# Experts taken in the order of their full blocks, their parts made by ScalarE and VectorE inside the loop; token rows laid by partition in DRAM

**Trace summary.** The page is one execution under the profiler, slowest core; times in us unless marked ns, Lnnn a source line. Parts: engine busy times, 40 slices in busy tenths (PEclk is TensorE's granted clock), DMA queues, the critical chain, the costliest instruction groups (busy, mean ns, idle before and its releaser), DMA issues.

```text
span 663.6 us, 17785 instructions
## 1 busy us (share of the span) xinstructions
PE 558.4 (84%) x5890; PEld 475.0 (72%) x5890; DVE 523.6 (79%) x1524; ACT 365.2 (55%) x680; POOL 397.4 (60%) x459
## 2 busy tenths in 40 slices
PE   5989885669687799999999999952787667999997
PEld 5867764658586699999999999942565543566665
DVE  5898989599989866666766666526999597999996
ACT  2388991134463344444444444422568937999995
POOL 1054776999999887588888833340011024887655
PEclk9875656779799899999999999995999987999999
DMA  8999731564335148698888958739793200011112
GB/s 328 370 363 416 257 125 43 125 149 82 113 89 129 25 124 179 78 107 99 108 100 103 99 67 69 121 37 316 267 330 112 65 1 1 18 41 42 41 46 75
DMA packets 103166, 87.23 MB, mean 131 GB/s; under 512 B 55075, under 2 KB 94883, under 8 KB 102054
## 3 DMA queue, kind: packets, MB, share of 16 engines
q1 hardware_dynamic: 89782, 68.27, 36.9%
q0 software_dynamic: 13296, 17.83, 17.4%
HBM read 44.35 MB, written 32.41 MB: 116 GB/s over the span
## 4 chain that ended last, share of the span: by engine, by line
PE 51%; DVE 21%; issue 7%; ACT 5%; DMA 2%; SPq 2%; DVEq 1%; ACTq 0%; POOLq 0%
PE banks L812 22%; PE banks L825 12%; PE banks L1858 4%; PE banks L1834 4%; PE banks L1837 2%; DVE hidden_T_low L1232 2%; PE banks L1848 2%; DMA expert_rows_in<-rows_of_tokens 1%; PE banks L1774 1%; PE banks L1767 1%; DVE hidden_T L1226 1%; DVE ffn_amax L2095 1%; ACT hidden_ffn L1727 1%; DVE w_of_block L1218 1%; PE banks L1759 1%
## 5 line engine op out<-in xcount | busy, mean ns | idle before, releaser
L812 PE MATMUL banks<-z_turned,w_of_block 128*128 128x128 f16 x3408 | 206.6, 222 | 5.7 <-DMA z_turned<-z_rows 4.7
L812 PEld LDWEIGHTS banks<-z_turned,w_of_block 128*128 128x128 f16 x3408 | 200.7, 99 | 9.2 <-DVE w_of_block L1218 5.4
L605 POOL DMA_INDIRECT rows_of_tokens<-x_rows,row_tokens x71 | 118.2, 1665 | 60.3 <-ACT x_rows L697 40.4
L825 PE MATMUL banks<-w_parts,hidden_T_high 128*128 x568 | 100.6, 279 | 23.9 <-DVE hidden_T_low L1232 23.7
L688 ACT ACTIVATE hidden_T_high<-hidden_T 128x512 f16<-128x512 f32 x71 | 44.8, 630 | 136.6 <-DVE hidden_T L1226 131.5
L583 POOL DMA_INDIRECT z_rows<-z_parts,places_in_regions x64 | 74.7, 1167 | 69.9 <-DVE z_parts L1030 40.9
L1226 DVE SCALAR_TENSOR_TENSOR hidden_T<-banks,blk_scales,silu_T 128x512 f32<-128x512 f32 x71 | 53.2, 749 | 79.4 <-PE banks L812 76.3
L1218 DVE COPY w_of_block<-w_parts 128x4096 f16 x71 | 91.2, 1284 | 2.9 <-issue 2.9
L681 ACT ACTIVATE silu_T<-banks,blk_scales 128x512 f32<-128x512 f32 x71 | 48.6, 685 | 60.3 <-PE banks L812 60.3
L825 PE MATMUL banks<-w_parts,hidden_T_low 128*128 x284 | 79.1, 279 | 0.0
L825 PEld LDWEIGHTS banks<-w_parts,hidden_T_high 128*128 128x128 f16 x568 | 54.1, 99 | 34.6 <-issue 27.1
(11 more groups left out here) (283 smaller groups left out, 1216.8 us busy)
## 6 DMA issues: line engine op xcount, KB each, us to landing
w_of_block<-in_ctx_and_x_turned SPq DMA_DIRECT2D x16, 512.0 KB, 5.7
w_parts<-in_w SPq DMA_DIRECT2D x7, 1024.0 KB, 8.4
x_rows<-in_x SPq DMA_DIRECT2D x8, 512.0 KB, 7.0
rows_of_tokens<-x_rows SPq DMA_DIRECT2D x8, 512.0 KB, 4.2
rows_of_tokens<-zero_rows SPq DMA_DIRECT2D x8, 512.0 KB, 3.6
w_last_in<-in_ctx_rows SPq DMA_DIRECT2D x32, 128.0 KB, 3.2
x_rows<-rows_of_tokens SPq DMA_DIRECT2D x8, 512.0 KB, 5.4
expert_rows_in<-rows_of_tokens SPq DMA_DIRECT2D x32, 128.0 KB, 5.1
```

Source lines behind the costliest of these rows:

```text
L605: pool.indirect_dma_start(token_rows[:, :], bass.IndirectOffsetOnAxis(ap=dest[:, j:j + 1], axis=0), X1[:, j % T, :], None, compute_op=ALU. ...
L812: mm = pe.matmul(PS[:, 1 + half + 2 * u, hc * P:(hc + 1) * P], win[:, u, wp, c, at:at + P], zturn[:, j % ZB, k, :], start=(n == 0), stop=( ...
L825: mm = pe.matmul(PS[:, 6 + u, 0:D], gg[:, u, c * P:(c + 1) * P], W3[:, e, wp, c, :].rearrange("p a d -> p (a d)"), start=(n == 0), stop=(n ...
```

**Starting point.**

| | us |
|---|---|
| median of 3 runs | 666.26 (666.19 to 666.51) |
| the profiled execution | 665.4 |
| its span, first to last instruction | 663.6 |
| attention of layer 0, to the first up product | 120.5 |
| expert loop, to the last down product | 320 |
| layer 1 | 222 |

**Task.**

```python
x = x + _L0_xattn_ref(_layernorm(x, axis=-1), ctx_1024)
x = x + _L0_ffn_ref(_layernorm(x, axis=-1), w12, w3, gate_w)      # 8 experts, top 2
x = x + _L1_xattn_ref(_layernorm(x, axis=-1), ctx_1024, ctx_1024, mask)
x = x + _L1_ffn_ref(_layernorm(x, axis=-1), w1, b1, w2, b2)
...
h12 = jnp.einsum('btd,ehd->bteh', x, w12)
hidden = jax.nn.silu(h12[..., :H]) * h12[..., H:]
expert_out = jnp.einsum('bteh,edh->bted', hidden, w3)
y = jnp.sum(total_probs[..., None] * expert_out, axis=-2)
```

**Patch.**

- **Experts by rank.** Once 20 tiles are routed, the table sorts the experts by their count of full blocks, most first, and blocks go in that order. Rank k's experts start at block 4k + 1 or later. The table carries slots instead of expert numbers: there are nine slots for eight experts, expert e is loaded raw into slot e, and the parts of rank k are written to the slot that rank k - 1's raw weights left (rank 0 to the ninth). The engines read these slots into registers.
- **Parts by ScalarE and VectorE.** GpSimd's `prepare` is gone. Rank 0's parts are made in the last steps of the attention stage, rank 1's high parts there too; the rest stands in the expert loop, `high_w` at blocks 4k - 5 and 4k - 4, `low_w` at 4k - 4 to 4k - 2. `hold` waits on the count of low parts. The scales of all experts are made at once, at step 26, and the table starts at step 27 (before: 29).
- **Scatters.** GpSimd scatters all 32 tiles in a row; the last six tiles' rows are made at blocks 13 to 18 (before: 8 to 13). Its hand-outs use eight semaphores of their own (before: the fourteen of the scatters).
- **DRAM rows by partition.** Token (tile t, partition p) has row p x 32 + t instead of t x 128 + p, so four tiles of a partition are 4 KB in one piece.
- **Layer 1.** `load_rows` loads four tiles at once and the contexts come in pairs, into the place of `z_parts`.

```diff
-        GROUPS = ((0, PRE), (PRE, E))
-        total_step = {14: 0, 27: 1}
-        high_step = {16: (0, 0), 18: (0, 1), 20: (1, 0), 21: (1, 1), 24: (2, 0), 25: (2, 1)}
-        low_step = {18: (0, 0), 19: (0, 1), 20: (0, 2), 22: (1, 0), 23: (1, 1), 24: (1, 2), 26: (2, 0), 27: (2, 1), 28: (2, 2)}
-        TABLE_STEP = 29
...
...
+        TOTAL_STEP = 25
+        TABLE_STEP = 27
+        high_step = {28: (0, 0), 29: (0, 1), 30: (1, 0)}
+        low_step = {29: (0, 0), 30: (0, 1), 31: (0, 2)}
+        high_at = {4 * k - 5 + kind: (k, kind) for k in range(2, E) for kind in range(2)}
+        low_at = {4 * k - 4 + n: (k, n) for k in range(1, E) for n in range(3)}
...
-            def prepare(e):
-
-                pool.wait_ge(w_in[e], 32)
-                ch = Chain(pool, w_steps, 18 * (e - PRE))
...
-                        ch.link(pool.tensor_tensor(raw[:, cols], raw[:, cols], wsc[:, kind, e:e + 1].broadcast_to([P, H]), ALU.mult))
-                        ch.link(pool.tensor_copy(high[:, cols], raw[:, cols]))
-                        ch.link(pool.tensor_tensor(low[:, cols], raw[:, cols], high[:, cols], ALU.subtract))
...
-            for e in range(PRE, E):
-                prepare(e)
-            for t in range(SOON, T):
+            for t in range(T):
                 scatter(t)
...
+            def high_w(k, kind):
+
+                after(act, w_low, 3 * k - (2, 0)[kind] if k else 0)
+                a.activation(part(kind, to[k], 0), raw(kind, own_slot[k]), ACT.Copy,
+                             scale=by_rank[:, 7 + kind, k:k + 1]).then_inc(w_high, 1)
...
+            def low_w(k, n):
+                dve.wait_ge(w_high, 2 * k + 1 + n // 2)
+                after(dve, w_low, 3 * k - (1, 1, 0)[n] if k else 0)
...
+                if j in low_at:
+                    low_w(*low_at[j])
...
-                dve.wait_ge(w_ready, (e[j % READ] & (E - 1)) + 1)
+                dve.wait_ge(w_low, 3 * min(E, max(j - 1, 0) // 4 + 1))
...
+                    ch.post(v.tensor_tensor(every, hot_rank[:, :, :].unsqueeze(2).broadcast_to([P, E, 7, E]),
+                                            facts[:, :, :].unsqueeze(1).broadcast_to([P, E, 7, E]), ALU.mult))
...
-                by_token = token_rows[PAD:, :].rearrange("(n t p) d -> p n t d", n=2, p=P)
+                by_token = token_rows[PAD:, :].rearrange("(n p t) d -> p n t d", n=2, p=P)
...
-                    sp.dma_start(rows[:, t % RB, :], by_token[:, 1, t, :]).then_inc(r_in[t % R], 16)
+                    k = Q * g % RB
+                    sp.dma_start(rows[:, k:k + Q, :], by_token[:, 1, Q * g:Q * g + Q, :]).then_inc(r_in[k // Q], 16)
```

More of the change, by code:

```diff
@@ L319, in layer0 @@
         own_j = sb("block_of_partition", [P, 1])
-        own = sb("values_of_block", [P, 5])
+        own = sb("values_of_block", [P, 6])
         taken = sb("blocks_taken", [P, E])
+        facts = sb("facts_of_experts", [P, 7, E])
+        by_rank = sb("facts_by_rank", [P, 9, E + 1])
+        hot_rank = sb("rank_one_hot", [P, E, E])
+        order = sb("slots_by_rank", [P, 2 * E], I32)
         y = work[:, 0:Q * (D + E)].rearrange("p (u d) -> p u d", u=Q)
@@ L367, in layer0 @@
         told_got, weighed = sem("told_got"), sem("rows_weighed")
-        moved_out = scattered
-        w_ready, w_steps = sem("moe_experts_ready"), sem("moe_w_steps")
+        handed = [sem(f"rows_handed{k}") for k in range(HANDED)]
+        all_handed = sem("all_rows_handed")
         SCALE = 13
+        FIRST_LINKS, SECOND_LINKS = 17, 14
         SET_UP = 10
@@ L445, in part3, with raw, part, slots_by_rank @@
-        def part3(e, part):
-            return part_w3(W3, e, part)
+        def raw(kind, at):
+            return raw_of((W12, W3)[kind], at)
+        def part(kind, at, which):
+            return part_of((W12, W3)[kind], at, which)
+        def slots_by_rank(eng):
+            _, found = nc.values_load_multi_w_load_instructions(
+                order[0:1, :], engines=(eng,), min_val=0, max_val=E,
+                skip_runtime_bounds_check_because="numbers of experts, or of the slot beside theirs")
+            return [bass.ds(n, 1) for n in found[E:]], [bass.ds(n, 1) for n in found[0:E]]
@@ L628, in gpsimd @@
                 hand_out(j)
-            for j in range(NB - ZP, NB):
-                pool.wait_ge(moved_out[j % ZP], moved(j))
-            pool.sem_inc(w_ready, 1)
+            for j in range(NB - HANDED, NB):
+                pool.wait_ge(handed[j % HANDED], moved(j))
+            pool.sem_inc(all_handed, 1)
         def scalar(act):
@@ L1167, in block_tables @@
+                ch.post(v.tensor_scalar(by_rank[:, 0, :], by_rank[:, 2, :], float(REGION), None, ALU.mult))
+                if not again:
+                    ch.post(v.tensor_copy(order[:, :].rearrange("p (c k) -> p c k", c=2), by_rank[:, 1:3, 0:E]))
+                    assert ch.n == ORDERED, ch.n
                 yield
@@ L1432, in layer1 @@
         b3_made = sem("b1_parts")
-        c_in = [sem(f"c1_in{k}") for k in range(R)]
-        r_in = [sem(f"rows_in{k}") for k in range(R)]
+        r_in = [sem(f"rows_in{k}") for k in range(RB // Q)]
         w_in = [sem("w1_in"), sem("w2_in")]
```

357 lines of the change are left out of this document (173 added, 184 removed).

**After the run.** Run time went down by 2.5%.

The changed kernel takes 648.0 us (median of 10 runs, 645.83 to 649.81), the kernel before 665.59 (10 runs, 661.88 to 666.51): ratio 0.9747, 95% interval 0.9727 to 0.9767. That is 17.6 us less; 22.5 less was forecast.

The account below looks back on a forecast made before the run. Early blocks were taken as bound by VectorE, stretched while GpSimd computes, later ones by TensorE. Terms -4.7 - 16.3 - 1.5 = -22.5 us took 665.4 to 642.9, by the median 643.8; range 630 to 660.

Parts of the forecast that it names:

- What bounds the early blocks: Blocks 0 to 17: while GpSimd computes, VectorE's small and large instructions stretch and TensorE waits; 32.1 us lost.
- Up to the first up product: Attention stage and table: -3.9 us in tiles 16 to 27, then +1.1 and -1.9; together -4.7 (-9 to +1).
- Blocks 0 to 27: Early expert loop: 32.1 us of loss go, 15.8 come in their place; -16.3 us (-29 to +11.8).
- block 1's wait and low parts of blocks 0 to 6: Expert loop: 1.5 us left of block 1's wait for told columns, 3.2 us by which blocks 0 to 6 overrun.
- weighing: Expert loop: weighing eight blocks' rows falls on blocks 6, 14 and 22, each with a low part; +3.3 us.
- exponential's table: Expert loop: the exponential's table load stays; of VectorE's 3.06 us wait behind it 2.0 are kept.
- high parts: Expert loop, ScalarE: w12 high parts delay the next silu and hidden rows, +5.0 us; w3 parts +0.8.
- The start of layer 1: Layer 1's first loads: one issue instead of four and larger pieces, partly hidden; -1.5 us (-3 to 0).
- The layout: Layer 1's first 1 MB of loads: 3.0 us with 1 KB pieces, 2.5 with larger ones; half a microsecond.
- Low parts on the path: Rival, expert loop: TensorE's down product waits for each low part, blocks gain only 3.4 us; 656.7 us; chance 0.2.
- Nothing hidden: Rival, expert loop: all 43.9 us of high and low parts come out on the path; 671.9 us; chance 0.07.
- TensorE throughout: Rival: TensorE sets the pace everywhere, -29 us in the blocks and -9 ahead of them; 625 us; chance 0.1.

Follow-up runs that it names:

- prepare_short: The kernel before, with GpSimd's 90 instructions for five experts' parts cut to 8 of 512 columns: 634.9 us, ratio 0.9547.
- gpsimd_work: The changed kernel with 48 computing instructions on GpSimd, on scratch nobody reads, after its twentieth scatter: 670.44 us, ratio 1.0077.
- old_layout: The changed kernel with the tokens' rows in DRAM laid tile by tile as before (pieces of 1 KB): 647.7 us, ratio 0.9726.
- low_short: The changed kernel with VectorE's 21 low parts in the expert loop cut to 8 columns each: 634.12 us, ratio 0.9536.
- the two short runs: low_short, and the changed kernel with ScalarE's twelve high parts in the expert loop cut to 8 columns each: 634.12 and 636.21 us.
- rows_first: The changed kernel with SyncE issuing layer 1's loads of token rows ahead of the paired contexts: 643.28 us, ratio 0.9670.
- all_three: The changed kernel with rows_first's order, high parts in three pieces behind the silu, low parts behind the hidden rows' low part: 629.61 us, ratio 0.9476.

**Why the prediction came out as it did.**

**What bounds the early blocks** was named rightly: prepare_short and gpsimd_work show it from both sides. That VectorE's instructions "both stretch", small and large, was too broad: the hidden rows never did (743 ns on the mean in the early blocks before, 750 after).

**Up to the first up product**: -6.4 for -4.7, inside the range, but its parts were not. Tiles 16 to 27 took 34.6 us by the masks (56.56 to 91.18, for the earlier trace rows), 1.4 less and not 3.9; from tile 27 to the first up product it was 22.9 for 26.7, 3.7 less and not 0.8; and 1.3 came ahead of tile 16. Why the eleven tiles did not come down to the 32.1 us that TensorE needs was not tried. That the weights would come last there held (the wait of 2.38 us above). In the runs with the same attention stage the first up product lies between 112.5 and 116.2 us, so one execution says this to within some 2 us.

**Blocks 0 to 27**: the loss went down by 11.4, not by 16.3. The term that failed is the 15.8 us of what comes in the place of the old loss; it measured 21.3, and 18.9 in old_layout. The blocks two behind a high part, priced at 5.8 us, lost 9.9. By low_short high parts alone cost about 2.6, so it is not their own delay that was put too low: the low parts in the same blocks were taken as hidden, and the sum had no term for the two together. By its own items:

| item | forecast | measured |
|---|---|---|
| block 1's wait and low parts of blocks 0 to 6 (blocks 1 to 4) | 1.5 + 3.2 | 5.0 |
| weighing (blocks 7, 8, 15, 16, 23, 24) | 3.3 | 3.1 |
| exponential's table (block 11) | 2.0 | 2.0 |
| high parts (two blocks behind each: 5, 6, 9, 10, 13, 14, 17, 18, 21, 22, 25, 26) | 5.0 + 0.8 | 9.9 |
| others (12, 19, 20, 27, 28) | 0 | 1.3 |

The split is by blocks, and blocks 5 and 6, which hold low parts of the first item too, stand with the high parts (2.0 us). The high parts were priced by the delay of the silu alone, and the low parts as covered by the block's 3.99 us alone. Where both fall on one block neither cover is left, which the two short runs show. Of the 5.0 us, 1.7 are block 2 of this execution (rows_first's had it too): TensorE's granted clock was 0.92 on the mean in 120 to 130 us and 0.91 in the next ten, and an up product took 3.59 us instead of 2.84; in old_layout the same block lost 0.16.

**The start of layer 1**: -1.5 was forecast and +3.8 came; this step had the wrong sign. The start itself gained 0.2 us: from the down product of block 69 to ScalarE's first rows of layer 1 it is 439.18 - 418.75 = 20.4 us, 20.6 before. One issue in place of four was saved, but VectorE's first sum now waits for four tiles' rows, not for one. And "loads that come sooner gain nothing" did not ask which loads come later: the pairs of contexts were costed at nothing, without a list of what stands in SyncE's queue behind a wait that gets longer. rows_first shows the order as the cause.

**The layout** was given half a microsecond for larger pieces, and the time shows none of it. The 358 GB/s that the prediction took from the Trainium skill ("DMA: Bandwidth & Descriptors", section "Bandwidth") are there a core's share when both cores of a pair stream, beside 425 GB/s measured for a large load with the other core idle. The rates of this program on one core (417 before, 411 and 390 after) lie between the two, so they do not speak against the Trainium skill, and the prediction set the wrong one of its figures against the row. What it drew from 358, that longer rows bring next to nothing here, was nearer than the row.

**The rivals.** Low parts on the path (656.7) was half of the truth: they are on the path, but they cost most where the silu is late too. Nothing hidden did not come; of some 44 us of added work 14 to 16.5 came out on the path. TensorE throughout (625) is what all_three nearly reaches, by another order of the same work.

**The sum** fell inside its range with two of its steps off by some 5 us each, the early blocks and layer 1. A part of that was made up by 1.7 us more than forecast up to the first up product, whose own terms were wrong, and by 0.8 us behind it that nobody had forecast; that was luck.

**What to carry to other kernels.**

Before work is moved to an engine that is "idle", see from the trace which of its instructions would run beside another engine's SBUF work, and compare the durations of the same instruction with and without it: here 48 instructions on GpSimd cost the kernel 22 us. Work that is put into a block belongs behind what the bounding engine waits for, and two such pieces on two engines must be added up along one block, not each against its own engine's free time. And when a load is made larger or made to wait for two things, list what stands behind it in its queue.

**What was not expected of the hardware.**

- The prediction did not tell GpSimd's reading from its writing. Writing alone stretched VectorE's 16-bit copies from 1.23 to 1.65 us, nearly as much as the reading work did (1.69), while the low hidden parts, with two SBUF operands, were stretched by the reading work alone (0.69 to 1.02, against 0.69 beside writing).
- Pieces of 1 or 4 KB in the loads, and hand-outs to rows 32 KB apart, made no difference in time that can be measured: 0.9477 against 0.9476.
